# A chunk table built by 0/1 matrices and products instead of scattered entries

**Profile.** One profiled execution on the slowest core, in us unless ns is written; L12 is line 12 of the kernel. 1 busy time (PEld: TensorE's weight loads), 2 busy tenths in 40 slices (PEclk: granted clock), 3 DMA queues, 4 the chain that ended last, 5 costly groups with the idle time before them and its releaser, 6 DMA issues. The chain is left out here.

```text
span 1543.2 us, 21221 instructions
## 1 busy us (share of the span) xinstructions
PE 1302.3 (84%) x5761; PEld 678.0 (44%) x5761; DVE 1430.2 (93%) x1343; ACT 1038.9 (67%) x2091; POOL 1009.1 (65%) x1042
## 2 busy tenths in 40 slices
PE   4004899999999999999999999999999999999920
PEld 2002445454455455545454445445544554555410
DVE  8243999999999999999999999999999999999768
ACT  0002777777777777777777777777777776667445
POOL 6777888888878888888878887887888400000063
PEclk9555899999999999999999999999999999999965
DMA  2123445454455455444555455445444432332152
GB/s 58 21 61 85 96 129 141 126 131 128 132 137 134 125 135 134 131 128 130 138 132 128 130 138 133 127 130 138 132 127 132 130 100 86 99 95 73 55 159 67
DMA packets 174702, 177.85 MB, mean 115 GB/s; under 512 B 48076, under 2 KB 131499, under 8 KB 174586
## 3 DMA queue, kind: packets, MB, share of 16 engines
q1 hardware_dynamic: 142586, 159.41, 33.3%
q0 software_dynamic: 32000, 17.09, 9.3%
HBM read 87.51 MB, written 88.73 MB: 114 GB/s over the span
## 5 line engine op out<-in xcount | busy, mean ns | idle before, releaser
L559 POOL DMA_INDIRECT split<-x_parts,edge_src x784 | 856.5, 1093 | 235.1 <-issue 225.3
L925 PE MATMUL bank_sum<-em,row_onehot 128*128 128x512 f32 x1744 | 844.0, 596 | 0.8 <-ACT sum_rows L753 0.8
L1186 DVE TENSOR_TENSOR em<-bank_prod,h_rows 128x1024 f32<-128x1024 f32 x440 | 515.6, 1214 | 37.1 <-PE bank_prod L913 33.5
L925 PEld LDWEIGHTS bank_sum<-em,row_onehot 128*128 128x128 f32 x1744 | 313.5, 190 | 199.5 <-issue 162.5
L1204 DVE TENSOR_TENSOR em<-em 128x1024 f32<-128x1024 f32 x220 | 268.0, 1219 | 2.3 <-ACT em L712 2.3
L913 PE MATMUL bank_prod<-w_rows,partsT 100*128 100x512 bf16 x880 | 268.5, 387 | 0.7 <-DVE em L1186 0.7
L1229 DVE TENSOR_TENSOR em<-em,bank_max 128x2048 f32<-128x2048 f32 x110 | 251.1, 2283 | 3.7 <-ACT node_max L744 3.6
L712 ACT ACTIVATE em<-em 128x2048 f32<-128x2048 f32 x110 | 210.8, 1916 | 0.9 <-DVE em L1229 0.9
L753 ACT COPY sum_rows<-bank_sum 128x512 f32<-128x512 f32 x218 | 127.6, 585 | 104.2 <-PE bank_sum L925 104.2
L720 ACT CAST partsT<-bank_t 96x512 bf16<-96x512 f32 x220 | 117.2, 582 | 73.2 <-PE bank_t L882 72.9
L559 POOL DMA_INDIRECT rec<-sums,rec_from_i x4 | 4.0, 1004 | 243.1 <-DMA sums<-sum_rows 242.2
(11 more groups left out here) (210 smaller groups left out, 1255.6 us busy)
## 6 DMA issues: line engine op xcount, KB each, us to landing
sums<-sum_rows SPq DMA_DIRECT2D x110, 512.0 KB
rec<-split_records SPq DMA_DIRECT2D x220, 144.0 KB
split_records<-split SPq DMA_DIRECT2D x97, 288.0 KB, 2.1
mask<-tile_table SPq DMA_DIRECT2D x110, 192.0 KB, 3.3
split<-x_parts,edge_src POOLq DMA_INDIRECT x784
rel<-tile_table SPq DMA_DIRECT2D x110, 64.0 KB
edge_feat<-in_features SPq DMA_DIRECT2D x97, 64.0 KB
flag<-tile_table SPq DMA_DIRECT2D x110, 2.0 KB
```

The source lines that it names most:

```text
L559: return nc.gpsimd.indirect_dma_start(out, None, src, bass.IndirectOffsetOnAxis(idx, 0))
L925: mm = nc.tensor.matmul(sums_bank(t, g)[:, :], row_onehot[:, t % RING, g, :], em[:, t % RING, s * GROUPS + g, :, :, :].rearrange("p i m o ...
L1186: V.tensor_tensor(em[:, v, 2 * j:2 * j + 2, :, :, :].rearrange("p s i m o -> p s i (m o)"), bank_prod[j % 2][:, :, :].rearrange("p s (i x) ...
```

**Starting point.**

- median of 3 runs: 1544.68 us (1543.7 to 1545.16)
- the profiled execution: time, span: 1544.96 us, 1543.2 us
- TensorE matmul busy: 1302.3 us (84%)
- VectorE busy: 1430.2 us (93%)
- ScalarE busy: 1038.9 us (67%)
- GpSimd busy: 1009.1 us (65%)

**Task.**

```python
w_m = (efeat @ W_msg + b_msg).reshape(E, in_f, -1)
w_a = (efeat @ W_attn + b_attn).reshape(E, in_f, -1)
h_src = feat[src][:, :, None]
e1, e2 = w_m * h_src, w_a * h_src
seg_max = segment_max(e2, dst)
ex = exp(e2 - seg_max[dst])
denom = segment_sum(ex, dst)
ft = segment_sum(e1 * ex / denom[dst], dst)
out = layernorm(x + ft.sum(axis=1))
```

**Patch.** The one-hots of the segments come from a distance, computed on ScalarE, and one comparison, instead of two comparisons. The counts of odd columns are taken by ScalarE with Sign and an accumulated sum, the others by VectorE as before. The table in DRAM, its zeroing, its 25 scatters and its load are gone: for each of 25 node columns VectorE writes a matrix of rows (tile of the chunk, times the start of the node plus one) and one of places (column of the chunk), and TensorE sums their 25 products in PSUM. Two values are filled forward instead of five; the node's end comes from the next chunk's value, and the node's number from a running count of marks, with one more product placed in the tile loop. TensorE multiplies zeros in three places: 5 products ahead of the counts, 2 after the marks, 6 ahead of the first tile. SyncE stores groups 0 and 1 and loads group 5 before it places the weights. GpSimd goes through all groups in one loop.

```diff
+            act.wait_ge(mid_ready, 1)
+            for c in range(COLS // SEG_COLS):
+                for h in range(2):
+                    at = slice(c * SEG_COLS, (c + 1) * SEG_COLS)
+                    nc.scalar.activation(seg_dist[0:SEG_P, h, at, :], seg_iota[0:SEG_P, at, :], ACT.Abs,
+                                         bias=seg_mid[0:SEG_P, h:h + 1]).then_inc(seg_far, 1)
+            part1(0)
+            part1(1)
+            act.wait_ge(edge_ready, 1)
+            for j in range(1, COLS, 2):
+                act.wait_ge(sub_ps, j + 1)
+                since(act, sub_signed, j // 2 - 1)
+                nc.scalar.activation(sub_sign[:, j // 2 % 2, :], count_banks[j % len(count_banks)][:, 0:SEG], ACT.Sign,
+                                     bias=node_edge[:, j:j + 1], scale=-1.0,
+                                     accum_out=sign_sum[:, j // 2:j // 2 + 1]).then_inc(sub_signed, 1)
...
                 for h in range(2):
-                    link(V.tensor_scalar(seg_after[0:n, at, :], seg_iota[0:n, at, :], seg_before[0:n, h:h + 1], None,
-                                         ALU.is_gt))
-                    places = V.scalar_tensor_tensor(out=seg_onehot[0:n, h, at, :], in0=seg_iota[0:n, at, :],
-                                                    scalar=seg_end[0:n, h:h + 1], in1=seg_after[0:n, at, :],
-                                                    op0=ALU.is_le, op1=ALU.mult)
...
+                    v_eng.wait_ge(seg_far, 2 * c + h + 1)
+                    places = V.tensor_scalar(seg_onehot[0:n, h, at, :], seg_dist[0:n, h, at, :], seg_half[0:n, h:h + 1],
+                                             None, ALU.is_le)
...
             pool.wait_ge(xs_stored, 16)
-            gather_features(0)
-            gather_features(1)
-            pool.wait_ge(entry_ready, 1)
-            pool.wait_ge(zeroed, 16)
-            for j in range(NODE_COLS):
-
-                n = NODE_P + 1 if j == 0 else NODE_P
-                nc.gpsimd.indirect_dma_start(chunk_d, bass.IndirectOffsetOnAxis(chunk0_i[0:n, j:j + 1], 0),
-                                             entry[0:n, j, :], None).then_inc(entry_stored, 16)
-            for q in range(2, PREP_FIRST):
-                gather_features(q)
-            for q in range(PREP_FIRST, PREPS + 2):
+            for q in range(PREPS + 2):
                 gather_features(q)
                 rest1(q - 1)
                 rest2(q - 2)
...
+            def stay_awake(bank, times):
+
+                for _ in range(times):
+                    nc.tensor.matmul(bank[:, :], zeros[:, 0:P], zeros[:, :], start=True, stop=True)
+
+            pe.wait_ge(consts, 1)
+            stay_awake(bank_max, 5)
...
+            for j in range(NODE_COLS):
+                n = NODE_P + 1 if j == 0 else NODE_P
+                pe.wait_ge(place_ready, j + 1)
+                mm = nc.tensor.matmul(marks_ps, place_rows[0:n, j, 0:TILES], place_cols[0:n, j, :],
+                                      start=(j == 0), stop=(j == NODE_COLS - 1))
+            mm.then_inc(marks_ready, 1)
+            stay_awake(bank_t[1], 2)
...
+            stay_awake(bank_t[1], 6)
             pe.wait_ge(base_copied, 1)
             pe.wait_ge(w_placed, 160)
...
+                if t == -2:
+                    pe.wait_ge(nodes_counted, 1)
+                    nc.tensor.matmul(bank_sum[0:TILES, 384:385], before[0:TILES, 0:TILES], c_node[:, WIDE - 1:WIDE],
+                                     start=True, stop=True).then_inc(nodes_ps, 1)
...
+            for j in range(NODE_COLS):
+                n = NODE_P + 1 if j == 0 else NODE_P
+                V.tensor_scalar(place_rows[0:n, j, 0:TILES], row_iota[0:n, 0:TILES], place_tile[0:n, j:j + 1],
+                                place_val[0:n, j:j + 1], ALU.is_equal, ALU.mult)
+                V.tensor_scalar(place_cols[0:n, j, :], wide_iota[0:n, :], place_col[0:n, j:j + 1], None,
+                                ALU.is_equal).then_inc(place_ready, 1)
...
-            v_eng.wait_ge(table_landed, 16)
-            for a in range(COLUMNS):
-                link(V.tensor_tensor_scan(filled[:, a, :], zeros[0:TILES, 0:WIDE], table[:, :, a], 0.0,
-                                          ALU.add, ALU.max))
+            v_eng.wait_ge(marks_ready, 1)
+            link(V.tensor_scalar(c_mark[:, :], marks_ps, 0.0, None, ALU.is_gt))
+            link(V.tensor_tensor(c_begin[:, :], c_mark[:, :], chunk_iota[:, :], ALU.mult))
+            for a, marks in ((0, c_begin[:, :]), (1, marks_ps)):
+                link(V.tensor_tensor_scan(filled[:, a, :], zeros[0:TILES, 0:WIDE], marks, 0.0, ALU.add, ALU.max))
...
             sp.wait_ge(consts, 1)
-            sp.dma_start(chunk_d.rearrange("(t j) c -> t (j c)", t=TILES), zeros[0:TILES, :]).then_inc(zeroed, 16)
...
+            store_prep(0)
+            store_prep(1)
+            load_prep(PREP_RING)
             sp.wait_ge(w_split, 1)
...
-            sp.wait_ge(entry_stored, 16 * NODE_COLS)
-            sp.dma_start(table[:, :, :], chunk_d.rearrange("(t j) c -> t j c", t=TILES)).then_inc(table_landed, 16)
             sp.wait_ge(rel_ready, 1)
```

More of the change, by code:

```diff
@@ L52 @@
 WORDS = H_AT + SLOTS * H_WORDS
-COLUMNS = 5
+CARRIES = 2
 LAST_BASE = NUM_BLOCKS - P
@@ L73, in gnn_kernel @@
 def gnn_kernel(nc, feat_d, src_d, seg_rows_d, seg_last_d, x_d, w_d, b_d, out_d):
-    chunk_d = nc.dram_tensor("chunk_table", [CHUNKS, COLUMNS], F32, kind="Internal").ap()
     split_d = nc.dram_tensor("split_records", [NUM_BLOCKS, WORDS], I32, kind="Internal").ap()
@@ L100, in gnn_kernel @@
         ident = sb("ident", [P, P])
-        ident16 = sb("ident16", [P, P], BF16)
         before = sb("before", [P, P])
-        zeros = sb("zeros", [P, COLUMNS * WIDE])
+        wide_iota = sb("wide_iota", [P, WIDE])
+        zeros = sb("zeros", [P, 2 * WIDE])
         slot_iota = sb("slot_iota", [P, GROUPS, SLOTS, FEAT])
@@ L122, in gnn_kernel @@
         seg_open = sb("seg_open", [P, 1])
+        seg_mid = sb("seg_mid", [P, 2])
+        seg_half = sb("seg_half", [P, 2])
         seg_index = sb("seg_index", [P, 2], F16)
         node_shift = sb("node_shift", [P, COLS])
+        node_edge = sb("node_edge", [P, COLS])
+        sign_sum = sb("sign_sum", [P, COLS // 2])
         start = sb("start", [P, COLS])
@@ L135, in gnn_kernel @@
         chunk0_i = sb("chunk0_i", [P, NODE_COLS], I32)
-        entry = sb("entry", [P, NODE_COLS, COLUMNS])
+        place_i = sb("place_i", [P, NODE_COLS], I32)
+        place_tile = sb("place_tile", [P, NODE_COLS])
+        place_col = sb("place_col", [P, NODE_COLS])
+        place_val = sb("place_val", [P, NODE_COLS])
         has_edges = sb("has_edges", [P, NODE_COLS])
@@ L141, in gnn_kernel @@
         f_rec = sb("f_rec", [TILES, 4, FEAT])
[L144 to L147, removed]
+        filled = sb("filled", [TILES, CARRIES, WIDE])
+        tile_ends = sb("tile_ends", [CARRIES, TILES + 1])
+        tile_carry = sb("tile_carry", [TILES, CARRIES])
+        node_carry = sb("node_carry", [TILES, 1])
+        c_mark = sb("c_mark", [TILES, WIDE])
+        c_next = sb("c_next", [TILES, WIDE])
+        c_start_i = sb("c_start_i", [TILES, WIDE], I32)
+        c_blk_i = sb("c_blk_i", [TILES, WIDE], I32)
         c_node = sb("c_node", [TILES, WIDE])
@@ L216, in gnn_kernel @@
         bank_sum = ps("bank_sum", [P, BOTH])
+        count_banks = [bank_prod[0][:, 0, :], bank_prod[0][:, 1, :], bank_prod[1][:, 0, :], bank_prod[1][:, 1, :],
+                       bank_t[0][:, :], bank_t[1][:, :]]
         def sums_bank(t, g):
@@ L225, in gnn_kernel @@
         seg_iota = em_flat[:, 0:cells].rearrange("p (c n) -> p c n", c=COLS)
-        seg_after = em_flat[:, cells:cells + cells // 2].bitcast(F16).rearrange("p (c n) -> p c n", c=COLS)
-        seg_onehot = em_flat[:, 2 * cells:3 * cells].bitcast(F16).rearrange("p (h c n) -> p h c n", h=2, c=COLS)
-        rows_at = 3 * cells
+        seg_dist = em_flat[:, cells:3 * cells].rearrange("p (h c n) -> p h c n", h=2, c=COLS)
+        seg_onehot = em_flat[:, 3 * cells:4 * cells].bitcast(F16).rearrange("p (h c n) -> p h c n", h=2, c=COLS)
+        rows_at = 4 * cells
         seg_rows = em_flat[:, rows_at:rows_at + 2 * SEG].bitcast(I32).rearrange("p (h e) -> p h e", h=2)
@@ L231, in gnn_kernel @@
         sub_less = em_flat[:, rows_at + 3 * SEG:rows_at + 4 * SEG].bitcast(BF16).rearrange("p (u e) -> p u e", u=2)
+        sub_sign = em_flat[:, rows_at + 4 * SEG:rows_at + 5 * SEG].bitcast(BF16).rearrange("p (u e) -> p u e", u=2)
+        place_rows = em_flat[:, 0:NODE_COLS * P].rearrange("p (j t) -> p j t", j=NODE_COLS)
+        place_cols = em_flat[:, NODE_COLS * P:NODE_COLS * (P + WIDE)].rearrange("p (j c) -> p j c", j=NODE_COLS)
+        marks_ps = bank_prod[1][0:TILES, 1, 0:WIDE]
         def region(at, k, width):
@@ L261, in gnn_kernel @@
         loads = sem("loads")
-        zeroed = sem("zeroed")
         consts = sem("consts")
@@ L265, in gnn_kernel @@
         seg_landed = sem("seg_landed")
```

(144 more changed lines are left out.)

**Effect.** Change in run time: -2.9%.

The changed kernel takes 1501.03 us (median of 4 runs, 1498.01 to 1502.26) against 1544.92 us for the kernel before (4 runs). The ratio is 0.9714, with a 95% interval of 0.9697 to 0.9731: 2.9% or 43.9 us faster. The profiled execution took 1500.14 us, with a span of 1498.3 us.

What follows compares the result with a forecast made beforehand. The prediction took the kernel to be bound by GpSimd where the change acts and the tile loop by VectorE. From 1544.7 us it took 41.7 for the scatters and about 1 for the clock: 1502 us, range 1494 to 1512.

Steps and rivals of the forecast that it cites:

- The loop runs at VectorE's pace, so that an earlier start is all that counts: Tile loop: VectorE is busy 399.46 us of 400 from 800 to 1200 us; only an earlier start shortens the time.
- The start hangs on GpSimd's order: Before the first tile: GpSimd's first subtraction, at 122.77 us behind 48 gathers, holds VectorE's first product, which waits 18.37 us.
- What is added lies beside that path: Before the first tile: added VectorE work, 18 us of comparisons and some 15 us of table work, lies beside GpSimd's path.
- The scatters and their wait are worth 41.7 us: GpSimd amid the gathers: scatters 29.8 us, issue between them 7.3 us, waiting for entries 4.6 us; removal gives 41.7 us.
- The fifty comparisons and the table work end before GpSimd does: VectorE before the first tile: comparisons at most 0.356 us each, from about 45 us or sooner; all ends before 81 us.
- The new one-hots move nothing that sets the end; slow gathers saved at the start and new ones beside the matrices cancel within 5 us: GpSimd's gathers: fewer of 2.80 us instead of about 0.95 at the start, more beside the matrices, cancelling within 5 us.
- The zero products give about 1 us through TensorE's clock: First tiles: zero products make TensorE faster by a few us, an estimate; the sum counts about 1 us for the clock.

**Why the prediction was right, and where it was off.**

The prediction said 1502 us, in a range of 1494 to 1512; the kernel took 1501.03 us. The main cause of the gain is the one it named: 25 scatters of GpSimd, and the wait for their data, stood in front of gathers on which the first tile depends. Shown: with scatters of the same number put back into the changed kernel, for their time alone, it took 1537.76 us instead of 1501.03 (36.7 us of a gain of 43.9), and GpSimd's first subtraction, which ScalarE's casts for the first tile wait for, moved from 77.05 to 116.16 us.

- *The loop runs at VectorE's pace, so that an earlier start is all that counts.* Right. The subtraction of the maxima, which VectorE does once in each tile, came 46.1 us earlier in the first tile and 46.4 us in the last; VectorE was busy 398.90 us of 400 in the middle of the loop, as before.
- *The start hangs on GpSimd's order.* Right. In the trace after, the same chain runs from GpSimd's subtraction over ScalarE's casts and TensorE's products to VectorE's first product, with waits of 6.23, 6.68 and 7.67 us.
- *What is added lies beside that path.* Nearly. The node count, a new product of TensorE in the tile loop, and the copies that follow it on VectorE stand ahead of VectorE's first product, which comes 43.8 us earlier where GpSimd's subtraction comes 45.7 us earlier. The next wait for GpSimd took these 1.9 us up: the first tile's subtraction of the maxima is 46.1 us earlier.
- *The scatters and their wait are worth 41.7 us.* Right in this kernel. The 16th gather and the 17th were 43.0 us apart in the kernel before and follow at the usual 1.25 us in the one after, a difference of 41.7 us. But the prediction leaves out a condition: the last eight of the 48 gathers need an index tile that SyncE loads, and SyncE's load was moved ahead too. In its old place, by rows of the two traces, these gathers would have begun some 9 us later (near 75.8 us instead of 66.94), and so much of the gain would have been lost. That is an estimate; no run has the old order.
- *The fifty comparisons and the table work end before GpSimd does.* Right in the outcome: at 73.8 us, with 7.67 us of waiting behind. When the one-hots were made the old way, by two comparisons on VectorE, and the table came 5.8 us later, VectorE still waited 6.44 us. The sizes were off: the larger comparisons took 0.407 us in the mean and not at most 0.356, and the other work up to 73.8 us took 24.5 us and not 15. What made up for this is that the comparisons began at 34.88 us, where the prediction said 45 or sooner.
- *The new one-hots move nothing that sets the end; slow gathers saved at the start and new ones beside the matrices cancel within 5 us.* This step failed, though its 5 us cover what it missed. The start saved 3.9 us up to the sixth gather, and nothing was lost beside the matrices of rows and places: there the gathers stayed at 0.94 to 0.96 us although VectorE was busy 14.46 us of 14.5. With the one-hots made the old way again the first subtraction came 4.6 us and the last tile 3.7 us later; the times, 1503.1 us against 1501.03, agree in direction but are too close to tell apart. The prediction priced the matrices like the one-hots. The instructions that a gather meets differ: 1.09 and 1.95 us long, with 16-bit results, at the old one-hots; 0.32 to 0.57 us, with 32-bit results, at the matrices. Which of these spared the gathers was not separated. Length alone is not it: in the tile loop gathers beside instructions of 1.2 to 2.3 us with an input in PSUM kept 0.94 to 0.97 us.
- *The zero products give about 1 us through TensorE's clock.* Too much, as far as the runs tell: without those ahead of the first tile the kernel took 1500.02 us, and without any 1500.09 us, and the last tile moved by 0.3 us and not at all. The first tiles wait for GpSimd, and ran at about half speed (1.2 GHz; granted 0.54 from 90 to 110 us) all the same.

So the near hit of the sum is in part a coincidence: the one-hots brought some 4 us that were not counted, the clock brought nothing that shows, and in the medians the whole gain is 43.9 us where the last tile of the profiled execution comes 46.4 us earlier. Of this difference 1.5 us is a longer finish in that execution, which took from 93.6 to 95.5 us in executions of the new kernel and its variants; the rest, about 1 us, lies between these two executions (44.8 us apart) and the medians, and is less than the 4.3 us over which the runs of the changed kernel spread.

**What to carry to other kernels.**

Where an engine works in order, an instruction costs everything behind it, also when its result is not urgent: look for what stands in front of the work that opens the loop, and price the removal by that engine's own time, not by the latency of the data. Then ask whether the work that moves forward has its inputs by then. Busy time of a neighbour is a poor price for its interference, and so is the length of its instructions alone; look in the trace for what the work took beside instructions of the same kind, with their inputs in the same memory. Here warming TensorE up was worth nothing that shows, as it then waited for another engine.

**What the runs showed of the hardware that was not expected.**

- An indirect gather of GpSimd took 0.94 us, with 0.30 us of issue behind it, both beside an idle VectorE and beside one that was full of instructions of 0.32 to 0.57 us. Beside instructions of 1.09 and 1.95 us in turn it took up to 2.81 us, and beside single ones of 1.09 us with gaps of 0.49 us it took 1.27 us (1.94 us where it met two). In the tile loop it kept 0.94 to 0.97 us beside instructions of 1.2 to 2.3 us with an input in PSUM, and took up to 1.98 us beside those of 0.68 to 1.22 us with both inputs in SBUF.
- Of the 25 comparisons of 125x256 values beside the gathers, 17 took 0.34 or 0.35 us and 7 took 0.52 to 0.57 us, while the gathers kept their 0.94 us. That it is then VectorE that waits for GpSimd was not tested.
- TensorE's clock fell back between the zero products and the tile loop. The six products ahead of the first tile began their passes 0.86 us apart, and 0.43 us apart from about 67.5 us on; but after 6.68 us of waiting for ScalarE the first tile ran with a granted clock of 0.50 (78.7 to 83 us), which is 1.2 GHz.
